# Expert blocks: sixteen gathered row tiles and eight result tiles in flight, instead of eight and four

## The edit

`U` is the number of row tiles and of their semaphores, and also the number of blocks in a loop body: 2 unrolled bodies ahead of the loop, then 10 turns of 16 blocks instead of 22 turns of 8. The result tiles get a ring of their own, `Y_RING`; the four PSUM slots that they are evicted from stay. In the last stage the four gathers of a token tile share two semaphores instead of having four, so VectorE waits for them in pairs.

```diff
-U = 8
+U = 16
+Y_RING = 8
...
-        yb = sb("yb", [P, 4, D], F32)
+        yb = sb("yb", [P, Y_RING, D], F32)
...
-        stored = [sem(f"stored{r}") for r in range(4)]
+        stored = [sem(f"stored{r}") for r in range(Y_RING)]
...
-                    j, r = U * it + u - AT_Y, (u - AT_Y) % 4
+                    j, r = U * it + u - AT_Y, (u - AT_Y) % Y_RING
                     sp.wait_ge(y_copied, j + 1)
                     sp.dma_start(y_dram[bass.ds(j * P, P), :], yb[:, r, :]).then_inc(stored[r], 16)
             run(sp, step, AT_Y)
-            for r in range(4):
-                sp.wait_ge(stored[r], 16 * (NBLK // 4))
+            for r in range(Y_RING):
+                sp.wait_ge(stored[r], 16 * (NBLK // Y_RING))
...
                     j, r = U * it + u - AT_Y, (u - AT_Y) % 4
+                    at = (u - AT_Y) % Y_RING
                     act.wait_ge(y_ready, j + 1)
-                    if not isinstance(it, int) or j >= 4:
-                        act.wait_ge(stored[r], 16 * (it * (U // 4) + (u - AT_Y) // 4))
-                    act.activation(yb[:, r, :], psum[:, 4 + r, 0:D], ACT.Copy).then_inc(y_copied, 1)
+                    if not isinstance(it, int) or j >= Y_RING:
+                        act.wait_ge(stored[at], 16 * (it * (U // Y_RING) + (u - AT_Y) // Y_RING))
+                    act.activation(yb[:, at, :], psum[:, 4 + r, 0:D], ACT.Copy).then_inc(y_copied, 1)
...
-        gathered = [[sem(f"y_gathered{i}_{k}") for k in range(TOPK)] for i in range(RING)]
+        gathered = [[sem(f"y_gathered{i}_{h}") for h in range(2)] for i in range(RING)]
...
-                        .then_inc(gathered[t % RING][k], 16)
+                        .then_inc(gathered[t % RING][k // 2], 16)
...
-                    dve.wait_ge(gathered[t % RING][k], 16 * (t // RING + 1))
+                    if k % 2 == 0:
+                        dve.wait_ge(gathered[t % RING][k // 2], 32 * (t // RING + 1))
```

## What the kernel has to compute

```python
h = _layernorm(x, axis=-1) * (1 + cb) + sb
logits = xf @ expert_sel.T                       # xf: h as 4096 x 256
sel = jax.nn.sigmoid(logits)
sel_val, sel_idx = jax.lax.top_k(sel, N_HEADS)   # N_HEADS = 4
gates = gates.at[jnp.arange(N)[:, None], sel_idx].set(sel_val)
h = jnp.einsum('nd,kde->nke', xf, keys)          # per expert 256 -> 128
scores = jax.nn.relu(h) * gates[:, :, None]
out = jnp.einsum('nke,kev->nv', scores, values)  # per expert 128 -> 256
x = x + gb * out
```

## Where the time went without the edit

| | before |
|---|---|
| median of 3 runs | 1362.06 us (1358.64 to 1366.4) |
| profiled execution | 1360.9 us, span 1359.1 us |
| GpSimd busy in the span | 997.9 us (73%) |
| VectorE, TensorE, ScalarE busy | 927.9, 844.0, 827.7 us |
| row gathers (L1283) | 192, 984 ns each |
| result stores (L1273) | 192, 128 KB each |
| result gathers (L1388) | 128, 951 ns each |

### Its profile

The page is one execution under the profiler, slowest core; times in us unless marked ns, Lnnn a source line. Parts: engine busy times, 40 slices in busy tenths (PEclk is TensorE's granted clock), DMA queues, the critical chain, the costliest instruction groups (busy, mean ns, idle before and its releaser), DMA issues. The chain is left out here.

```text
span 1359.1 us, 23653 instructions
## 1 busy us (share of the span) xinstructions
PE 844.0 (62%) x6997; PEld 668.5 (49%) x7044; DVE 927.9 (68%) x1460; ACT 827.7 (61%) x1601; POOL 997.9 (73%) x763
## 2 busy tenths in 40 slices
PE   4377787876877777778776512279999986800000
PEld 2165666656666566666665410137777774600000
DVE  2388998988989889899898747983333331245554
ACT  3678888897898878988866220377777773500000
POOL 2187999999899999999999720017777774367776
PEclk7689999998999999999989955559999997955555
DMA  8412405217043061250520059006767779844444
GB/s 276 64 63 2 126 1 84 71 28 127 1 29 125 10 108 38 29 125 1 68 87 28 0 175 335 0 16 194 205 203 203 205 188 122 139 150 128 131 131 120
DMA packets 156937, 140.56 MB, mean 103 GB/s; under 512 B 78057, under 2 KB 132778, under 8 KB 156594
## 3 DMA queue, kind: packets, MB, share of 16 engines
q1 hardware_dynamic: 141490, 97.46, 28.0%
q0 software_dynamic: 15360, 41.96, 14.2%
HBM read 103.28 MB, written 36.09 MB: 103 GB/s over the span
## 5 line engine op out<-in xcount | busy, mean ns | idle before, releaser
L907 DVE TENSOR_TENSOR_SCAN state<-decay,psum 128x512 f32<-128x512 f32 x512 | 580.1, 1200 | 43.0 <-PE psum L723 42.9
L373 POOL TENSOR_TENSOR state<-state,c_all 128x1024 f32<-128x1024 f32 x256 | 541.5, 2140 | 41.5 <-DVE state L907 27.1
L529 ACT ACTIVATE decay<-delta,a_neg 128x512 f32<-128x512 bf16 x512 | 337.5, 714 | 66.8 <-DVE state L907 60.5
L1283 POOL DMA_INDIRECT xg<-h_scratch,token_i x192 | 188.9, 984 | 183.7 <-POOLq L1034 110.8
L723 PE MATMUL psum<-ident_f,state 128*128 128x128 f32 x2048 | 284.3, 285 | 26.3 <-ACT y_tok L537 16.0
L711 PE MATMUL psum<-b_diag,duT 128*128 128x128 bf16 x2048 | 167.6, 228 | 151.1 <-DVE state L907 140.8
L723 PEld LDWEIGHTS psum<-ident_f,state 128*128 128x128 f32 x2048 | 234.4, 148 | 30.4 <-ACT y_tok L537 17.2
L711 PEld LDWEIGHTS psum<-b_diag,duT 128*128 128x128 bf16 x2048 | 127.9, 102 | 203.6 <-DVE state L907 179.3
L1299 DVE COPY w_buf<-weights_sb 128x512 f32 x192 | 85.1, 452 | 191.6 <-PE psum L1348 178.3
L1388 POOL DMA_INDIRECT y_gathered<-y_scratch,slot_i x128 | 121.7, 951 | 59.1 <-issue 38.4
L1341 PE MATMUL psum<-xT,w_buf 128*128 128x128 f32 x768 | 124.1, 286 | 17.0 <-ACT xT L1310 16.8
(11 more groups left out here) (160 smaller groups left out, 1034.1 us busy)
## 6 DMA issues: line engine op xcount, KB each, us to landing
y_scratch<-yb SPq DMA_DIRECT2D x192, 128.0 KB
b_diag<-diag_scratch SPq DMA_DIRECT2D x64, 256.0 KB, 5.4
c_all<-c_scratch SPq DMA_DIRECT2D x32, 512.0 KB, 5.0
weights_sb<-in_keys SPq DMA_DIRECT2D x4, 2048.0 KB, 18.1
weights_sb<-in_values SPq DMA_DIRECT2D x4, 2048.0 KB, 18.0
h_scratch<-h SPq DMA_DIRECT2D x8, 512.0 KB, 3.3
out_dram<-res SPq DMA_DIRECT2D x32, 128.0 KB, 1.7
x_all<-in_x SPq DMA_DIRECT2D x1, 3584.0 KB, 15.5
```

Source lines behind the costliest of these rows:

```text
L373: pool.tensor_tensor(st, st, c_all[:, 2 * g:2 * g + 2, :], ALU.mult).then_inc(pool_done, 1)
L529: ins = act.activation(decay[:, j % DA_RING, i, :], delta[:, c, :], ACT.Exp, scale=a_neg[:, c, n:n + 1])
L907: ins = dve.tensor_tensor_scan(state[:, j % H_RING, i, :], decay[:, j % DA_RING, i, :], scan_in[:, j % 2, i:2 * SEQ:2], 0.0, ALU.mult, ALU ...
L1283: pool.indirect_dma_start(xg[:, j % U, :], None, h2_dram, bass.IndirectOffsetOnAxis(ap=token_i[:, j:j + 1], axis=0)).then_inc(gathered[j % ...
```

## A guess before measuring

GpSimd's gather issue was taken to bound the blocks up to about 1115 us, DMA transfers their end. Gains of 2.4, 1.5 and 1.5 us, less 0.5 us for paired waits, gave 5 us less: 1357 us, range 1344 to 1364.

## Timing with the edit

New time over old: 1.0064, so slower.

The kernel with the change takes 1370.3 us (median of 15 runs, 1365.68 to 1376.71), the kernel before 1362.16 us (15 runs, 1357.75 to 1366.4). The ratio is 1.0064, with a 95% interval of 1.0047 to 1.0080. The profiled execution has a span of 1367.6 us, 8.5 us more than before.

A forecast was written before the change was run, and what follows sets the result against it.

The forecast's parts named there:

- nothing to win up to the used blocks' end: Up to about 1115 us GpSimd sets the pace, TensorE needs little more than 1.1 us a block; those 200 us should stay.
- GpSimd's 1.25 us a gather: Row gathers up to about 1115 us: 0.95 us of work and 0.30 us of issue for each block.
- the 1150 us that I had estimated: Last row gather, issued at 1171.79 us before, would go out near 1150 us without the waits for tiles.
- why the end is slow: End of the block stage: unused blocks all gather one row, slowing the gather queue; 2.1 us of all DMA engines per block.
- the transfers stay: End of the block stage: DMA engines stay busy until about 1182 us, even if the last gather goes out earlier.
- the idle twentieth: DMA engines from 1120 to 1160 us, 0.94 busy: more tiles in flight can fill the idle part, 2.4 us.
- The gain that I summed, 5 us: Whole kernel: idle DMA time, ramp and drain filled at the block stage's end, less a paired-wait cost; 5 us less.
- the 1.5 us for the ramp at 1117 to 1130 us: DMA ramp at 1117 to 1130 us: more tiles in flight fill some of it, about 1.5 us.
- 1371 us: Slower case, chance 0.10: sixteen gathers in flight hold stores back, eight more blocks computed after the last transfer, 1.1 us each.
- 0.5 us on the paired waits of the last stage: Last stage: paired waits add one accumulation behind the last gather, 0.5 us.

## Review

### Why the prediction was wrong

The prediction was 1357 us, 5 us less, with a range of 1344 to 1364 us; the kernel took 1370.3 us, 0.64% more than the 1362.16 us before.

**The main cause.** The kernel always runs 192 blocks, but the reference's choices for these inputs fill only 157 (for each expert its pairs divided by 128, rounded up, summed). The trace of before fits: the 157th gather goes out at 1112.46 us, and the DMA engines fill up from about 1117 us. The 35 behind them gather one and the same row of HBM 128 times each. Such a gather is slow, some 1.9 us of the gather queue's time a block (48 packets at 25 a microsecond), and together they fill the DMA engines for some 65 us at the end of the stage. With sixteen row tiles GpSimd issues all of these gathers early, up to sixteen are in flight at once, and the stores of results, which share the engines with them, get on at a third of the gathers' pace: from 1146 to 1178 us the stores finished 879 packets and the gathers 859, a store is some 140 packets and a gather 48, and a result tile came free only every 5.3 us. The gathers are then over at about 1178 us, and sixteen blocks are still to be computed, nearly all at 1.10 us each, with the DMA engines 36.5% busy; in the kernel before, seven were left behind ScalarE's last wait for a store. That tail lasts 18.1 us where it lasted 6.7. With gathers held to eight blocks ahead, and nothing else of the change altered, the tail was 6.7 us again, the stage of blocks took 279.0 us in place of 289.8, and the kernel 0.9978 (0.9960 to 0.9996) of the time of the kernel before on the same chip.

**Right: nothing to win up to the used blocks' end.** I said that GpSimd's 1.25 us a gather sets the pace there, so a deeper ring hides nothing. The 157th gather goes out 201.4 us after the first before the change and 201.0 us after it. (The mean is 1.29 us: some gathers take longer than 0.95 us. So in the kernel with the change, without long waits, the last one went out at 1155.77 us, not at the 1150 us that I had estimated.)

**Right: why the end is slow.** I took it from the list entries, which are zero for unused slots, that the unused blocks all gather one row and that this clogs the gather queue. With the empty entries spread over many rows the stage of blocks took 256.3 us in the kernel before and 255.4 us with the change, against 282.1 and 289.8 us; the kernels ran at 0.9833 and 0.9811 of the time before.

**The step that failed: "the transfers stay", so more tiles in flight can only fill the idle twentieth.** The transfers did stay, but I treated their order as free. The time is the transfers' own only if the last of them is as short a way from the end as before. Deeper gathers move the gathers to the front and the stores, with the computing that waits for their tiles, to the back; there the engines that had been full stand at a third for 16 us, and the tail of computing grows by 11.4 us while the last wait for a store ends only 3.3 us earlier. Full DMA engines say that transfers set the time, not that any order of them gives the same time. The gain that I summed, 5 us, came only where gathers stayed at eight ahead: the stage took 279.0 us with eight result tiles, 282.1 us before with four, 3 us less, and the whole kernel 0.22% less (0.04 to 0.40%). The 5 us also held one term twice: the 1.5 us for the ramp at 1117 to 1130 us lie almost wholly inside the 1120 to 1160 us whose idle twentieth I had put at 2.4 us (from 1117 to 1120 us the engines were already 0.98 busy).

**The way in which it ended I had named, and held it unlikely.** One sentence said that sixteen gathers in flight hold the stores back and leave eight more blocks to compute at 1.1 us, 1371 us. That is what the trace shows: 21 results are evicted after the last gather is issued, where 12 were, and the stage is 7.7 us longer. That 1371 us is so near the measured 1370.3 is in part luck: the tail grew by more than the eight blocks, 11.4 us, and the earlier end of the waits, 3.3 us, and a longer last stage, 1.7 us, were not in that sum. I gave it one chance in ten, though the trace of before already had both signs: ScalarE waited for stores 19 times, 30.8 us in all, while the gather queue held 60.5% of the engines, and behind the last of these waits the stage ran on at 1.1 us a block, the pace of computing.

**A small term was mis-sized.** I put 0.5 us on the paired waits of the last stage. From its first gather to the end that stage took 165.9 us in the two profiles with a wait for each gather and 167.6 to 168.8 us in the six with paired waits, some 2 us more. That the pairing makes it was not tried alone.

On the sharing of the engines: the Trainium skill's page "DMA: Bandwidth & Descriptors", section "Queues, rings and completion order", says that each DMA engine takes the queues that have work in turn, a packet at a time. The trace agrees where both queues had work: 859 packets of the gathers and 879 of the stores in 32 us.

What stays open is the inside of the slow gather: the runs show that a packet takes three times as long when all entries name one row (0.51 us of an engine for 0.17 us), not where it waits.

### What to carry to other kernels

When a stretch is bound by DMA, ask what a deeper prefetch does to the order of the transfers: it can let loads overtake stores, and if the computing waits for the stores, the time comes back as a tail of compute; here the stage grew by 1.35 us for each block of run-ahead beyond eight. Allow as much run-ahead as keeps the engines full (four to eight blocks were enough here) and no more, or better, take the load away: padding entries that all name one row cost the kernel before 1.7%, where the rings moved it by 0.64%. And give buffers and run-ahead separate numbers, so that each can be set by itself.

### What the runs showed of the hardware that was not expected

- Gathering one row of HBM again and again made a gather packet three times as long: 0.51 us of an engine for 0.17 us. The gathers' time to landing was 20.3 us (median, with up to sixteen in flight) in the unused blocks, and 3.6 us where the entries were spread.
- Two queues with work on the same 16 engines finished nearly equal numbers of packets, 859 and 879 in 32 us, although one held 85.7% of the engines' time and the other 7.2%. The queue with more packets for each block lost.
- In the stretch in which TensorE had a block only every 5.3 us, its granted clock was 0.50, the lower level of 1.2 GHz; it was back at full (1.00) in the window from 1185 us, and the first two blocks behind the wait took 2.1 and 1.7 us in place of 1.1.
